# Attention with pair columns exchanged by DMA, a new order of work per engine, and the scan's input normalised by VectorE

## The chip, the cores and the metric

One core of one Trainium2 chip. The metric is device microseconds of one launch; a kernel is timed in several runs and the median stands for it. The core has five engines that run their own instruction streams in program order and wait for each other by semaphores: TensorE (PE in the profile; its weight loads are PEld), VectorE (DVE), ScalarE (ACT), GpSimd (POOL) and SyncE (SP, which here only issues DMAs).

## The reference

`x` is 8 sequences of 512 tokens, 128 features each, all in float32. Four layers with residuals follow each other:

```
x = x + attention(layernorm(x))      # rotary q and k, softmax, decay 0.9^|n-m| on the weights
x = x + ffn(layernorm(x))            # 64 routed experts of 32 hidden units, top 8, and 2 shared of 256
x = x + scan(layernorm(x))           # state = tanh(state * exp(A) + B x), 512 positions, 32 states
x = x + ffn(layernorm(x))            # the same weights again
```

In the attention, q and k are rotated by position: with `rot` the vector in which each pair (even, odd) of features is replaced by (-odd, even), q becomes `q * cos + rot(q) * sin`, where cos and sin carry a scale that grows with the position (for k its inverse). Scores are the products of rotated q and k, without further scaling.

```
x_even = x[..., 0::2]
x_odd  = x[..., 1::2]
rot = stack((-x_odd, x_even), axis=-1).reshape(x.shape)
return x * cos + rot * sin
```

The scan runs over the 512 positions of each sequence, 8 sequences at a time; its drive is the layernormed input times B.

## The kernel before

The residual `res` stays in SBUF for the whole launch: 128 partitions, 4 row tiles, 8 batches, 128 features. The launch is one long list of slots. Each engine walks the same slot numbers in order, and in each slot does what the tables ATTEND, PREPARE, FINISH, SCAN_IN and SCAN_OUT make due there, in the order in which its `stages` function lists it; so the tables set the order of work on each engine, and semaphores alone set the times.

The attention occupies the negative slots, 8 slots per batch. For one batch: VectorE takes mean and variance ("stats", "aggregate"), GpSimd the inverse deviation (`inv_std`, L460), ScalarE writes the normalised batch `xna` ("apply"), TensorE transposes it and ScalarE copies it to `xTa`. TensorE then makes four projections (L888): q, q with the columns of each pair swapped, k, and k swapped. VectorE multiplies each by its table out of PSUM (L672, cos for the plain one, signed sin for the swapped), GpSimd adds the two halves (`rotated`, L476) into qT and kT. Then, for each of four tiles of 128 queries: score tile (L855), maximum (L663), exponential (L542), transposes of the weights (helper L839), decay (L682), output tile (L864). "scale" and "x" put the result on `res`. The values are L892, their copy is L561. During batches 1 to 5 ScalarE and GpSimd split one fifth each of the feed-forward weights into a high and a low part ("split", "split_low").

The positive slots are the feed-forward part, 16 jobs (two layers of 8 chunks) of 20 slots: slot j of a job computes one group of 128 hidden units (first product L934 to L936, silu L587, gating L722 with the spread gates, split into high and low L597 and L524 or L732, second product L909 to L918). "prepare" is the router of a job and its normalisation, some 20 slots ahead of the job; SP copies the gates to HBM (L419) and spreads them back over the partitions (L434). The first chunk is row tile 0 of batches 0 to 3, the second the same tile of batches 4 to 7.

Between the two feed-forward layers the scan is woven in: "scan_in" takes statistics of a finished chunk (VectorE), inverse deviation and normalised `xns` (GpSimd, `ln_apply`, L466), transposes (TensorE, L839 with xns), copy to `xTs`, and the drive `bu`. Its 512 steps alternate between VectorE (L746) and ScalarE (L603). 

SP loads X in 8 pieces, then the projection weights, W1 and W2 whole, and 13 small tensors.

Of the kernel before, what the change touches and what calls it, by code (L numbers as in the profile page):

```python
# [12 lines left out]
P = 128  # L13
# [3 lines left out]
TI = L // P  # L17
NC = 2 * TI
G = NB // 2
# [21 lines left out]
SPLITS = 5  # L41
# [8 lines left out]
for _c in range(NC):  # L50
# [7 lines left out]
ATTEND_SLOTS = 8  # L58
ATTEND_FIRST = -18 - (NB - 1) * ATTEND_SLOTS
ATTEND = {  # L60
    "stats": -10, "aggregate": -9, "nmean": -8, "apply": -7, "transpose": -1,
    "q": 1, "q_swapped": 2, "k": 3, "k_swapped": 4, "values": 5,
    "rotate_q": 2, "rotate_q_swapped": 3, "rotate_k": 4, "rotate_k_swapped": 5, "add_q": 4, "add_k": 6,
    "copy_values": 6, "split": 4, "split_low": 7, "scale": 13, "x": 17,
}
for _i in range(TI):
    ATTEND.update({f"score{_i}": 7 + _i, f"exp{_i}": 8 + _i, f"weights{_i}": 10 + _i, f"decay{_i}": 11 + _i,
                   f"out{_i}": 13 + _i})
FIRST_SLOT, LAST_SLOT = ATTEND_FIRST + ATTEND["stats"] - 1, SLOTS + 10
CONSTANTS = ATTEND_FIRST + 6 * ATTEND_SLOTS + 4  # L70
# [29 lines left out]
def steps_at(s):  # L100
# [19 lines left out]
    "stats": -21, "aggregate": -20, "transpose": -14, "high": -12,  # L120
    "logits": -12, "low": -11, "maxima": -11, "replace": -10, "below_max": -10, "tanh": -9,
    "reciprocal": -8, "choose": -7, "scale": -5, "gateT": -3, "gate_parts": 3,
}
FINISH = {"evacuate": 5, "transpose": 7, "add": 7}
SCAN_IN = {"stats": 8, "aggregate": 9, "transpose": 12, "bu": 14}
# [3 lines left out]
def slot(task, what, c):  # L129
    if task in ("prepare1", "prepare2"):  # L130
        return begin(int(task[-1]) - 1, c) + PREPARE[what]
# [26 lines left out]
for _c in range(NC):  # L158
# [7 lines left out]
    0: (("attend", "score0"), ("attend", "score2")),  # L166
    1: (("attend", "score1"), ("attend", "score3")),
    2: (("attend", "weights0"), ("attend", "weights2")),
    3: (("attend", "weights1"), ("attend", "weights3")),
    4: (("attend", "q"), ("attend", "k")),  # L170
    5: (("attend", "q_swapped"), ("attend", "k_swapped"),
# [5 lines left out]
}  # L177
FILLS = {bank: sorted((slot(task, what, c), n, c) for n, (task, what) in enumerate(SIDE[bank]) for c in range(NC))
# [9 lines left out]
def of_tile(i):  # L188

    return i % 2, 2 + i % 2  # L190
# [6 lines left out]
def program(nc, X, Wqk, Wv, ropes, Dtab, ident, W1, W2, B1, B2, SB2, RW, RB, Acol, BwT, Bb, Ck, CD, DwT,  # L197
            gates, out):
    ctx = ExitStack()
    with ctx:  # L200
# [38 lines left out]
        stats = [sb(f"stats{i}", [P, 4, 6]) for i in range(3)]  # L239
        mv = [sb(f"mv{i}", [P, 4, 2]) for i in range(3)]  # L240
        veps = [sb(f"veps{i}", [P, 4]) for i in range(3)]
        rstd = [sb(f"rstd{i}", [P, 4]) for i in range(3)]
        xn = sb("xn", [P, 4, D])
        xT = sb("xT", [P, 512])
        xns = sb("xns", [P, 4, D])
# [805 lines left out]
```

## Time and profile before

Three runs: 729.42 us median (727.23 to 729.92). The profiled execution took 725.79 us, with a span of 724.0 us from its first to its last instruction, at a mean granted TensorE clock of 0.999 of full speed.

| engine | busy us | share of the span | instructions |
|---|---|---|---|
| TensorE, matmuls | 677.1 | 94% | 2929 |
| TensorE, weight loads | 455.6 | 63% | 2929 |
| VectorE | 510.4 | 70% | 1612 |
| ScalarE | 441.0 | 61% | 1170 |
| GpSimd | 327.6 | 45% | 322 |

Busy is the time in which an instruction of the engine is under way; matmuls overlap in their pipeline, so TensorE's figure is larger than its work. A row of instructions gives the start and the time in us, and in brackets the idle time of the engine before it and who ended it. A row of a wait gives the waiting instruction, the one waited for, the total, the number and the longest.

### The profile page before, as it was taken

How to read it: one execution, taken by the hardware profiler on the slowest of the kernel's cores; microseconds unless marked ns; L12 is line 12 of the kernel's file. 1: busy time of each engine (PE TensorE's matmuls, PEld its weight loads, DVE VectorE, ACT ScalarE, POOL GpSimd, SP SyncE). 2: the span in 40 equal slices, each digit the busy share in tenths (PEclk: the TensorE clock that was granted, in tenths of full speed). 3: DMA queues.
4: the chain of work that ended last, by engine and by line, in shares of the span. 5: the costliest groups of instructions: out<-in, count | busy, mean ns of one | idle time of the engine just before them, and what ended most of it. 6: DMA issues, size and time to landing. Idle time of an engine off the chain costs nothing.

```text
span 724.0 us, 10200 instructions
## 1 busy us (share of the span) xinstructions
PE 677.1 (94%) x2929; PEld 455.6 (63%) x2929; DVE 510.4 (70%) x1612; ACT 441.0 (61%) x1170; POOL 327.6 (45%) x322
## 2 busy tenths in 40 slices
PE   2899999799898989899989999998999999999997
PEld 1566676567665656566656566565756567777774
DVE  2688887585848686968686876878586867586653
ACT  2345443557464767676767657676667673766673
POOL 1353442345555555554554625263526252636342
PEclk9999999999999999999999999999999999999999
DMA  9200000376474746465473729090917483749390
GB/s 313 80 2 1 1 1 2 82 165 148 99 159 89 156 91 146 102 134 116 97 151 89 159 60 202 25 223 13 223 28 176 86 180 83 160 107 205 89 224 16
DMA packets 50400, 81.18 MB, mean 112 GB/s; under 512 B 6052, under 2 KB 14760, under 8 KB 49960
## 3 DMA queue, kind: packets, MB, share of 16 engines
q1 hardware_dynamic: 50056, 79.02, 49.0%
q10 hardware_dynamic: 288, 1.51, 0.5%
q8 instruction: 23, 0.38, 0.2%
q14 instruction: 33, 0.27, 0.1%
HBM read 76.31 MB, written 4.19 MB: 111 GB/s over the span
## 4 chain that ended last, share of the span: by engine, by line
PE 59%; DVE 18%; ACT 9%; POOL 6%; issue 5%; DMA 2%; POOLq 0%; SPq 0%; DVEq 0%
PE bank L918 12%; PE bank L934 6%; PE bank L935 6%; PE bank L936 6%; PE bank L839 5%; DVE hid L722 4%; DVE u L746 4%; PE bank L864 4%; PE bank L855 4%; PE bank L888 3%; ACT st L603 3%; PE bank L915 3%; POOL xns L466 3%; PE bank L909 3%; PE bank L910 3%
## 5 line engine op out<-in xcount | busy, mean ns | idle before, releaser
L524 POOL TENSOR_TENSOR hid_lo<-hid,hid_hi 128x512 fp32r<-128x512 f32 x112 | 143.3, 1280 | 283.2 <-ACT hid_hi L597 277.2
L587 ACT ACTIVATE bank<-bank,b 128x512 f32<-128x512 f32 x256 | 166.9, 652 | 70.7 <-PE bank L936 69.1
L722 DVE TENSOR_TENSOR hid<-bank,spread 128x512 f32<-128x512 f32 x256 | 174.5, 683 | 47.5 <-ACT bank L587 40.4
L918 PE MATMUL bank<-hid,w 128*128 128x512 f32 x366 | 186.5, 591 | 0.0
L934 PE MATMUL bank<-xh,w1l 128*128 128x512 f32 x320 | 177.6, 555 | 1.5 <-DVE hid L722 1.3
L746 DVE SCALAR_TENSOR_TENSOR u<-st,aexp,bank 128x2 f32<-128x2 f32 x512 | 107.6, 210 | 87.3 <-ACT st L603 87.1
L603 ACT ACTIVATE st<-u 128x2 f32<-128x2 f32 x512 | 104.3, 204 | 101.5 <-DVE u L746 100.3
L935 PE MATMUL bank<-xl,w1h 128*128 128x512 f32 x320 | 126.1, 394 | 0.0
L936 PE MATMUL bank<-xh,w1h 128*128 128x512 f32 x320 | 126.0, 394 | 0.0
L934 PEld LDWEIGHTS bank<-xh,w1l 128*128 128x128 f32 x320 | 60.4, 189 | 40.1 <-issue 17.7
L597 ACT CAST hid_hi<-hid 128x512 fp32r<-128x512 f32 x137 | 83.3, 608 | 0.0
L935 PEld LDWEIGHTS bank<-xl,w1h 128*128 128x128 f32 x320 | 60.6, 189 | 29.9 <-issue 25.2
L918 PEld LDWEIGHTS bank<-hid,w 128*128 128x128 f32 x366 | 68.8, 188 | 16.3 <-issue 0.5
L936 PEld LDWEIGHTS bank<-xh,w1h 128*128 128x128 f32 x320 | 60.0, 188 | 13.9
L915 PE MATMUL bank<-hid_lo,w2h 128*128 128x512 f32 x137 | 56.6, 413 | 8.4 <-POOL hid_lo L524 8.0
L909 PE MATMUL bank<-hid_hi,w2l 128*128 128x512 f32 x137 | 55.7, 406 | 0.1
L910 PE MATMUL bank<-hid_hi,w2h 128*128 128x512 f32 x137 | 53.8, 393 | 0.0
L460 POOL TENSOR_TENSOR rstd<-veps,mhalf 128x4 f32<-128x4 f32 x32 | 32.9, 1029 | 45.4 <-DVE veps L654 44.3
L466 POOL TENSOR_SCALAR xn<-res,mv,rstd 128x128 f32<-128x128 f32 x64 | 50.7, 804 | 1.7
L587 ACT ACTIVATE hid<-bank,b 128x512 f32<-128x512 f32 x64 | 43.2, 679 | 12.7 <-PE bank L936 12.5
L915 PEld LDWEIGHTS bank<-hid_lo,w2h 128*128 128x128 f32 x137 | 25.7, 187 | 23.3 <-POOL hid_lo L524 16.9
L864 PEld LDWEIGHTS bank<-v,pd 128*128 128x128 f32 x256 | 32.6, 192 | 9.6 <-issue 9.6
(99 smaller groups left out, 884.3 us busy)
## 6 DMA issues: line engine op xcount, KB each, us to landing
spread<-gates SPq DMA_DIRECT2D x256, 256.0 KB, 9.1
w<-W SPq DMA_DIRECT2D x2, 1280.0 KB, 8.8
res<-X SPq DMA_DIRECT2D x8, 256.0 KB, 7.0
gates<-gateT SPq DMA_DIRECT2D x16, 128.0 KB, 2.2
gateT<-gates SPq DMA_DIRECT2D x16, 128.0 KB, 6.1
out<-res SPq DMA_DIRECT2D x8, 256.0 KB, 9.4
rope<-ropes ACTq DMA_DIRECT2D x1, 1024.0 KB, 5.7
dtab<-Dtab ACTq DMA_DIRECT2D x1, 448.0 KB, 6.6
```

What stands on the lines that cost most here:

```text
L524: nc.gpsimd.tensor_tensor(hid_lo[:, n % NPB], hid[:, n % NSB], hid_hi[:, n % NPB].bitcast(F32), ALU.subtract).then_inc(lo_pool, 1)
L587: nc.scalar.activation(act_out, hid_ps[n % NHP][:], ACT.Silu, bias=b1[:, j:j + 1]).then_inc(silu_ready, 1)
L597: nc.scalar.copy(hid_hi[:, n % NPB], hid[:, n % NSB]).then_inc(hi_ready, 1)
L603: nc.scalar.activation(st[:, c, :, t], u[:], ACT.Tanh).then_inc(st_ready, 1)
L722: nc.vector.tensor_tensor(hid[:, n % NSB], hid_ps[n % NHP][:], spread[:, r // GC % NGB, r % GC], ALU.mult).then_inc(gated_ready, 1)
L746: nc.vector.scalar_tensor_tensor(u[:], before, aexp[:], drive, ALU.mult, ALU.add).then_inc(u_ready, 1)
L909: nc.tensor.matmul(y[:], w2l[:, cols], high, start=(j == 0), stop=False)
L915: nc.tensor.matmul(y[:], w2h[:, cols], low, start=False, stop=(j == NH - 1)).then_inc(used, 1)
L918: nc.tensor.matmul(y[:], w2[:, cols], hid[:, n % NSB], start=(j == 0), stop=(j == NH - 1)).then_inc(used, 1)
L934: nc.tensor.matmul(first[:], w1l[:, cols], xh[q % 2][:], start=True, stop=False)
L935: nc.tensor.matmul(first[:], w1h[:, cols], xl[q % 2][:], start=False, stop=False)
L936: nc.tensor.matmul(first[:], w1h[:, cols], xh[q % 2][:], start=False, stop=True).then_inc(hid_done, 1)
```

## The change

The columns of the projection weights are reordered on the host so that all even features stand in partitions 0 to 63 of the product and all odd ones in 64 to 127; the swapped weights are gone. TensorE makes one projection for q and one for k. ScalarE copies each out of PSUM into `raw`. SP copies the two halves of `raw` crosswise into `turned` by two DMAs each. VectorE multiplies `raw` by cos, GpSimd multiplies `turned` by the signed sin and adds the two. qT, kT, the statistics of the attention and `nmean` get two buffers, the values three.

A batch has 16 slots now, with one slot per engine's step, so that each engine has its own order. The router of the first job has its own table, further ahead. Banks: q and k in 0 and 1, scores in 3 and 4, weights in 2 and 5. The weights W1 and W2 are loaded in five groups, each behind the exchange of a batch; X from batch 3 on is loaded behind the exchange of batch 0. The spread of the first gates waits for the last score tile, its second group for the last batch.

In the scan, VectorE writes `xns` in place of GpSimd, in slot 11 behind the end of a job.

```
-ATTEND_SLOTS = 8
+ATTEND_SLOTS = 16
 ATTEND = {
+    "stats": -22, "aggregate": -22, "rstd": -23, "nmean": -19, "apply": -18, "transpose": -3, "x_turned": -5,
+    "q": -1, "k": 3, "values": -1, "copy_q": 3, "copy_k": 10, "copy_values": 8, "rotate_q": 7, "rotate_k": 11,
+    "turn_q": 10, "add_q": 10, "turn_k": 11, "add_k": 11, "split": 18, "split_low": 46, "score": (33, 33, 42, 45),
+    "maximum": (34, 35, 39, 40), "exp": (32, 33, 41, 44), "weights": (37, 44, 46, 48), "decay": (37, 39, 45, 47),
+    "out": (46, 47, 51, 51), "scale": 50, "x": 52,
 }
+FIRST_PREPARE = {
+    "stats": -59, "aggregate": -54, "normalise": -69, "transpose": -43, "turned": -46, "logits": -39,
+    "high": -49, "low": -13, "maxima": -42, "replace": -41, "below_max": -36, "tanh": -40, "reciprocal": -33,
+    "choose": -25, "scale": -22, "gateT": -19, "gate_copy": -23,
+}
-SCAN_IN = {"stats": 8, "aggregate": 9, "transpose": 12, "bu": 14}
+SCAN_IN = {"stats": 8, "aggregate": 9, "normalise": 11, "transpose": 12, "bu": 14}
...
+PROJECTED, SCORES, WEIGHTS = (0, 1), (3, 4), (2, 5)
...
+            def turn(b):
+                for i in range(2):
+                    sp.wait_ge(emptied[PROJECTED[i]], fills(PROJECTED[i], "attend", "qk"[i], b) + 1)
+                    if b > 0:
+                        sp.wait_ge(qk_ready, 2 * (b - 1) + i + 1)
+                    for half in range(2):
+                        sp.dma_start(turned[half * HALF:(half + 1) * HALF, i],
+                                     raw[(1 - half) * HALF:(2 - half) * HALF, i]).then_inc(turned_in[i], 16)
+            turn(0)
+            for b in range(3, NB):
+                load_x(b)
             for b in range(1, NB):
-                load_x(b)
-            sp.dma_start(w1[:], W1).then_inc(w_split, 16)
-            sp.dma_start(w2[:], W2).then_inc(w_split, 16)
+                turn(b)
+                if b <= SPLITS:
+                    group = weight_group(b - 1)
+                    sp.dma_start(w1[:, group], W1[:, group]).then_inc(w_split[b - 1], 16)
+                    sp.dma_start(w2[:, group], W2[:, group]).then_inc(w_split[b - 1], 16)
+                if b == 2:
+                    sp.wait_ge(consts_ready, 1)
+                    for dst, src in ffn_loads + cd_loads:
+                        sp.dma_start(dst, src).then_inc(w_ffn, 16)
...
                     if n == 0:
-                        sp.wait_ge(split_lo, SPLITS)
                         sp.wait_ge(qk_ready, 2 * NB)
-                        sp.wait_ge(emptied[S1], fills(S1, "attend", "values", NB - 1) + 1)
-                    if n == NR // GC:
+                        sp.wait_ge(filled[SCORES[1]], len(FILLS[SCORES[1]]))
+                    if n == 1:
                         sp.wait_ge(emptied[7], NB)
...
+            def turned_part(b, i):
+                pool.wait_ge(turned_in[i], 32 * (b + 1))
+                nc.gpsimd.tensor_tensor(turned[:, i], turned[:, i], rope[:, 2 * i + 1], ALU.mult).then_inc(turn_step, 1)
             def rotated(b, i):
+                if b > 1:
+                    pool.wait_ge(filled[SCORES[1]], fills(SCORES[1], "attend", "score3", b - 2) + 1)
+                pool.wait_ge(rot_ready, 2 * b + i + 1)
+                pool.wait_ge(turn_step, 2 * b + i + 1)
+                nc.gpsimd.tensor_tensor((qT, kT)[i][:, b % 2], rot[:, i], turned[:, i], ALU.add).then_inc(qk_ready, 1)
...
                 for c in due(s, "scan_in", "aggregate"):
                     inv_std(c, 1)
-                    ln_apply(c, block_of(c), xns, 1)
...
+                for i, what in enumerate("qk"):
+                    for b in due(s, "attend", f"copy_{what}"):
+                        act.wait_ge(filled[PROJECTED[i]], fills(PROJECTED[i], "attend", what, b) + 1)
+                        if b > 0:
+                            act.wait_ge(turned_in[i], 32 * b)
+                            act.wait_ge(rot_ready, 2 * (b - 1) + i + 1)
+                        nc.scalar.copy(raw[:, i], ps[PROJECTED[i]][:]).then_inc(emptied[PROJECTED[i]], 1)
...
-                        nc.vector.tensor_tensor(rot[:, i], ps[bank][:], rope[:, i], ALU.mult).then_inc(emptied[bank], 1)
+                        nc.vector.tensor_tensor(rot[:, i], raw[:, i], rope[:, 2 * i], ALU.mult).then_inc(rot_ready, 1)
...
+                for c in due(s, "scan_in", "normalise"):
+                    dve.wait_ge(rstd_ready[1], c + 1)
+                    for k in range(G):
+                        last = nc.vector.tensor_scalar(xns[:, k], block_of(c)[:, k], mv[1][:, k, 0:1], rstd[1][:, k:k + 1],
+                                                       ALU.subtract, ALU.mult)
+                    last.then_inc(ln_step[1], 1)
```

## Rows read from the trace of the kernel before

**Rows 1.** The page's chain that ended last: shares by line

```profile
PE bank L918 12%; PE bank L934 6%; PE bank L935 6%; PE bank L936 6%; PE bank L839 5%; DVE hid L722 4%; DVE u L746 4%; PE bank L864 4%; PE bank L855 4%; PE bank L888 3%; ACT st L603 3%; PE bank L915 3%; POOL xns L466 3%; PE bank L909 3%; PE bank L910 3%
```

**Rows 2.** Busy us (instructions) per engine from 52 to 66 us, clock, DMA share, GB/s

```profile
52.00:66.00 14.00, 13.83 (x80) 9.59 (x79) 11.69 (x28) 6.63 (x16) 6.15 (x6) 1.00 0.01 2
```

**Rows 3.** Chain of waits in the attention's middle: start, us on the chain, what

```profile
51.82 0.44 PE bank L839 x4
...
54.86 0.86 PE bank L888 x2
...
60.84 0.89 PE bank L864 x8
...
62.17 0.89 PE bank L892 x8
...
66.14 0.86 PE bank L855 x2
...
68.75 0.86 PE bank L888 x2
```

**Rows 4.** Timeline of the attention's start: start, us, engine, line, operation

```profile
12.64 1.11 PE L839 MATMUL bank<-idn,xna 128*128 128x128 f32 x4 [12.64 <-ACT xna L549]
...
14.43 6.42 PE L888 MATMUL bank<-xTa,wqk 128*128 128x512 f32 x8 [0.68 <-ACT xTa L556]
...
16.61 0.69 DVE L672 TENSOR_TENSOR rot<-bank,rope 128x512 f32<-128x512 f32 x1 [2.12 <-PE bank L888]
...
23.04 1.13 PE L855 MATMUL bank<-kT,qT 128*128 128x512 f32 x2 [1.30 <-POOL kT L476]
```

**Rows 5.** Timeline at the first product of the feed-forward part

```profile
135.55 0.47 PE L934 MATMUL bank<-xh,w1l 128*128 128x512 f32 x1
```

**Rows 6.** Single lines: duration in ns min/median/max, first and last start us

```profile
L672 DVE TENSOR_TENSOR rot<-bank,rope x32: 690/691/692, 16.6 to 116.5; 128x512 f32<-128x512 f32 x32
...
L561 ACT COPY v<-bank x8: 585/585/587, 21.8 to 120.3; 128x512 f32<-128x512 f32 x8
...
L476 POOL TENSOR_TENSOR kT<-rot x8: 1262/1277/1280, 21.7 to 117.4; 128x512 f32<-128x512 f32 x8
...
L419 SPq DMA_DIRECT2D gates<-gateT x16: 466/466/473, 135.5 to 682.2; - x16
...
L797 DVE TENSOR_SCALAR den<-th x16: 278/284/490, 127.3 to 672.8; 128x256 f32<-128x256 f32 x16
...
L703 DVE SCALAR_TENSOR_TENSOR nmean<-mv,rstd x8: 151/1225/1229, 10.7 to 93.3; 128x4 f32<-128x4 f32 x8
...
L654 DVE TENSOR_SCALAR veps<-mv x32: 169/170/1189, 9.3 to 653.4; 128x4 f32<-128x4 f32 x32
```

**Rows 7.** DMA issues: number, KB each, median us from issue to landing

```profile
spread<-gates SPq DMA_DIRECT2D x256, 256.0 KB, 9.1
...
gates<-gateT SPq DMA_DIRECT2D x16, 128.0 KB, 2.2
```

**Rows 8.** Timeline of TensorE's waits at the end of the stage

```profile
130.66 0.63 PE L839 MATMUL bank<-idn,p 128*128 128x128 f32 x4 [2.19 <-DVE pd L682]
...
144.52 0.50 PE L915 MATMUL bank<-hid_lo,w2h 128*128 128x512 f32 x1 [2.57 <-POOL hid_lo L524]
...
146.57 0.50 PE L915 MATMUL bank<-hid_lo,w2h 128*128 128x512 f32 x1 [0.39 <-DVE hid_lo L732]
```

**Rows 9.** TensorE's waits in total, and the timeline of the third

```profile
PE bank L839 <- POOL xns L466: 13.3, 8, 2.0
...
PE bank L934 <- DVE hid L722: 1.3, 4, 0.4
...
260.48 3.15 POOL L466 TENSOR_SCALAR xns<-res,mv,rstd 128x128 f32<-128x128 f32 x4
...
261.26 0.68 DVE L722 TENSOR_TENSOR hid<-bank,spread 128x512 f32<-128x512 f32 x1
...
263.69 0.66 PE L839 MATMUL bank<-idn,xns 128*128 128x128 f32 x4 [1.83 <-POOL xns L466]
```

More of the change, by code:

```diff
@@ L54 @@
 SLOTS = NH * len(JOBS)
-ATTEND_SLOTS = 8
-ATTEND_FIRST = -18 - (NB - 1) * ATTEND_SLOTS
+ATTEND_SLOTS = 16
 ATTEND = {
[L61 to L64, printed above, removed]
-}
[L66 to L70, printed above, removed]
+    "stats": -22, "aggregate": -22, "rstd": -23, "nmean": -19, "apply": -18, "transpose": -3, "x_turned": -5,
[3 more added lines that the diff above has]
+    "out": (46, 47, 51, 51), "scale": 50, "x": 52,
+}
+ATTEND_LAST = -1
+ATTEND_FIRST = ATTEND_LAST - max(max(_s) if isinstance(_s, tuple) else _s for _s in ATTEND.values()) - (NB - 1) * ATTEND_SLOTS
+for _what in ("score", "maximum", "exp", "weights", "decay", "out"):
+    ATTEND.update({f"{_what}{_i}": _s for _i, _s in enumerate(ATTEND.pop(_what))})
+FIRST_SLOT, LAST_SLOT = ATTEND_FIRST + min(ATTEND.values()) - 1, SLOTS + 10
+CONSTANTS, CONSTANTS_LOW = ATTEND_LAST + -85, ATTEND_LAST + -64
 def job(half, c):
@@ L130, in slot @@
     if task in ("prepare1", "prepare2"):
+        if job(int(task[-1]) - 1, c) == 0 and what in FIRST_PREPARE:
+            return ATTEND_LAST + FIRST_PREPARE[what]
         return begin(int(task[-1]) - 1, c) + PREPARE[what]
@@ L188, in of_tile @@
 def of_tile(i):
-    return i % 2, 2 + i % 2
+    return SCORES[i % 2], WEIGHTS[i % 2]
 def nth(chunks, q, j):
@@ L236, in program @@
         mhalf = sb("mhalf", [P, 4])
[L239 to L242, printed above, removed]
+        stats = [sb(f"stats{i}", [P, 4, 6]) for i in range(4)]
+        mv = [sb(f"mv{i}", [P, 4, 2]) for i in range(4)]
+        veps = [sb(f"veps{i}", [P, 4]) for i in range(4)]
+        rstd = [sb(f"rstd{i}", [P, 4]) for i in range(4)]
         xn = sb("xn", [P, 4, D])
@@ L277, in program @@
         hid_lo = sb("hid_lo", [P, NPB, 512], F32R)
+        spread = sb("spread", [P, NGB, GC, 512])
         yT = sb("yT", [P, 512])
@@ L295, in program @@
         w_ident = sem("w_ident")
-        w_split = sem("w_split")
+        w_split = [sem(f"w_split{g}") for g in range(SPLITS)]
         w_ffn = sem("w_ffn")
@@ L360, in resid, with ln @@
             return block_of(c).rearrange("p k d -> p (k d)")
+        def ln(i, n):
+            return i if i < 2 else 2 + n % 2
         def behind(s, lag):
@@ L613, in stages @@
                 for i, task in enumerate(("prepare1", "prepare2")):
-                    for c in due(s, task, "transpose"):
+                    for c in due(s, task, "turned"):
                         act.wait_ge(filled[S0], fills(S0, task, "transpose", c) + 1)
@@ L879, in attend @@
                     transpose4(ps[S1], lambda k: xna[:, k]).then_inc(filled[S1], 1)
[L880 removed]
+                for i, what in enumerate("qk"):
                     for b in due(s, "attend", what):
[L882 removed]
+                        bank = PROJECTED[i]
                         if i == 0:
@@ L1004, in tables @@
     angle = np.arange(L, dtype=f)[:, None] * inv_freq[None, :]
-    sign = np.where(np.arange(D) % 2 == 0, f(-1), f(1))[None, :]
     rows = []
     for s in (scale, f(1.0) / scale):
-        rows.append(np.repeat(np.cos(angle) * s, 2, axis=-1).T)
-        rows.append((np.repeat(np.sin(angle) * s, 2, axis=-1) * sign).T)
+        cos, sin = (np.cos(angle) * s).T, (np.sin(angle) * s).T
+        rows.append(np.concatenate([cos, cos]))
+        rows.append(np.concatenate([-sin, sin]))
     ropes = np.ascontiguousarray(np.stack(rows, axis=1), dtype=f)
```

128 lines of the change are left out of this document (65 added, 63 removed).

## The prediction

> **What bounds the kernel now.** The page's chain shares first, then the busy times by stretch, the chain batch by batch, and last TensorE's waits. The reader is to see in the shares by line that matmul lines lead the chain; other engines enter it with the scan's two lines, the gating, and GpSimd's L466 with 3% [rows 1]. By stretch: in 14 us of the middle of the attention stage TensorE is busy 13.83, VectorE 11.69, ScalarE 6.63, GpSimd 6.15 [rows 2]. "Busy" stretches a matmul over its pipeline, so I count TensorE's work by the pitch in the chain [rows 3]: 0.86 for one projection or score tile (two passes), 0.89 for eight small matmuls (the values, or one output tile), 0.44 for four transposes. One batch before has four projections (3.44), four score tiles (3.44), four output tiles (3.56), the values (0.89) and five groups of transposes (2.20): 13.53 us. Its period is 68.75 - 54.86 = 13.89. So 97% of a steady batch is TensorE's work and 0.36 is lost: **TensorE bounds the attention stage**, and work taken off it counts almost whole.
>
> The stage runs from the first transposes at 12.64 [rows 4] to the first product of the feed-forward part at 135.55 [rows 5], 122.9 us. Eight batches are 108.2 of it; 14.7 are idle time at both ends, a cold start (the first eight projection passes take 6.42 [rows 4] where the pitch makes 3.44) and the first chunk's router.
>
> **The change part by part.**
>
> *Projections.* Two of four go: 2 x 0.86 = 1.72 a batch [rows 3], 13.8 us in eight. A batch is then 11.81 us of TensorE. That is a gain only if nobody else needs more:
> - VectorE: 11.69 in 14 us is 11.60 in a period of 13.89 [rows 2]; two of its four rotations go (0.69 each [rows 6]), leaving 10.2.
> - ScalarE: 6.63 plus two copies out of PSUM, taken at the 0.585 of the copy of the values [rows 6]: 7.8.
> - GpSimd: 6.15 plus two multiplications, which the trace does not have; the additions of the same shape took 1.27 [rows 6], so 8.7.
> - SP: four more issues a batch, each taken at the 0.466 of L419 [rows 6]: 1.9.
>
> All stay below 11.81, VectorE by the least.
>
> *The exchange.* A projection now goes: copy (0.585), two issues (0.93), landing, multiplication (1.27), addition. The landing of a transfer between two halves of a tile is in no row. The nearest is the copy of the router's gates, 128 KB, also from 64 partitions of SBUF: 2.2 us median; the other end is the spread of the gates, 9.1 [rows 7]; below, nothing. I take 2.2, the row it is nearest to. In the middle of the stage the order covers it: sorted by their new slots, the projections of batch b+3 stand on TensorE ahead of or just behind the first score tiles of batch b+1, about two periods ahead of their use, and q and k have two buffers. If the landing outgrows that cover, the price is rival 3.
>
> *The start of the stage.* The new waits hold up what is queued behind them: on ScalarE (the copies) the values, the exponentials and the next apply; on GpSimd (the multiplications) the addition, the weight split and the next inverse deviation; on SP (the exchange) the loads of X from batch 3 on, the weight groups and thirteen small loads. Walking the first batch through: q's product is there when the old rotation starts, 16.6 [rows 4]; copy 17.2, issues and landing 20.3. k comes after the values, cold, about 19.7; copy, issues and landing 23.4; multiplication and addition 25.9. TensorE, finishing the third batch's values, starts the first score tile near 26.7 instead of 23.04 [rows 4]. Idle up to there: before 10.4 us less 5.2 of work (one group of transposes, four projections, one of values), 5.2; after 14.1 less 8.3 (three groups, five projections, three of values), 5.8. I add 0.6, and let the 0.36 a batch stand.
>
> *The end of the stage.* The first chunk's router moves about a batch forward, out of the last batch, where TensorE waits 2.19 today for a product that VectorE is late with [rows 8]; in return nothing fills the waits of the last two batches, which have no projections behind them. I take the two as equal, with 3 us to either side. The gates' spread can start when the last score tile is done; behind it TensorE waits 0.39 today [rows 8]. Gain 0.4. The 2.57 that TensorE waits for L524 just before [rows 8] I leave: GpSimd is then normalising the second chunk, which needs the last batch, before and after.
>
> *The banks, the split loads, the second set of statistics.* No work is added but the loads' issues, under a stage whose DMA engines are idle (share 0.01 [rows 2]). Nothing, inside the 3 us above.
>
> *The scan's input.* TensorE waits 13.3 us in eight places for L466 [rows 9]. In the third, GpSimd runs its four instructions for 3.15 from 260.48, VectorE's product of that slot ends at 261.26 + 0.68 = 261.94, and TensorE starts its transposes at 263.69 after a wait of 1.83 [rows 9]. The new slot puts four instructions of VectorE right behind that product; the inverse deviation they wait for is ready before 260.48. Their cost is in no row: the 128x4 operation of this kind (0.17) and the 128x512 rotation (0.69) are the ends, 0.7 to 2.8 for four; as 256 columns of this kind take 0.284 [rows 6], I take 0.85. They end at 262.8, 0.9 earlier than today: 0.9 of 1.83, so 6.5 of the 13.3. Behind them on VectorE waits the next product L722, and for that TensorE waits only 1.3 us in the whole stage today [rows 9]; that slack hides it. Ends: 0 if VectorE's lateness comes back through L722, 13.3 if the input is always there in time.
>
> *An operation held up by its neighbour.* The small product L703 reads two tiles of SBUF; it takes 0.151 at best and 1.225 at the median, the length of one GpSimd operation (1.27) more or less. L654 goes from 0.17 to 1.189. The old rotation, with one operand in PSUM, never leaves 0.69 [rows 6]. The new rotation has both operands in SBUF, so it may lose what L703 loses. I count no loss in the sum, as VectorE has 1.6 us to spare a batch; rival 1 is this loss. The Trainium skill ("SBUF — State Buffer", section "Who interferes with whom") says that VectorE and GpSimd share a pair of ports as an exclusive lock, and that whoever comes second waits for the whole instruction. The trace agrees in L703's 1.225. Nothing in the sum hangs on it.
>
> **The sum.** Against the profiled execution (725.79, with a span of 724.0 and 1.8 outside it): -13.8 + 0.6 - 0.4 - 6.5 = -20.1, so 705.7. That execution lies 3.6 below the median of the runs, 729.4; against the median the forecast is 729.4 - 20.1 = **709**. Its own range is 702 (all 13.3 given back) to 715 (3 us lost at the end of the stage, 3 in the scan's input).
>
> **Rivals.**
> 1. *VectorE becomes the bound of the attention stage.* For: the L703 row, and GpSimd is busy 8.7 of 12. If both new rotations lose what L703 loses, 1.07 each, VectorE has 10.2 + 2.1 = 12.3; it waits 2.3 in 14 us today [rows 2], and with half of that kept a batch takes 13.4. The stage then gains 0.5 x 8 = 4 and not 13.8: **719**. With all of the waits kept, 14.6, it would end at 729. Against: by the new order TensorE has some 1.6 us in hand ahead of the first weights of a batch (score tiles, output tiles and one projection before them).
> 2. *The scan's input gains nothing*, because VectorE passes its lateness on to L722: 709 + 6.5 = **716**. For: VectorE has the scan's steps in the same slots. Against: the 1.3 us above.
> 3. *Slower: the exchange lands late.* GpSimd takes q's multiplication and addition, k's, the split and the inverse deviation in order, 8.7 of a period of 12.2. A landing 3.5 us later than 2.2 fills that gap; from 5.7 on each microsecond of landing is one a batch, as raw and turned have one buffer each. At the spread's 9.1: 3.4 x 8 = 27, so **736**. It turns the sign from a landing of about 8.7. For: the 9.1. Against: that one is four transfers of 256 KB at a time, the gates' copy has idle DMA engines, as the middle of this stage has.
>
> **How the numbers follow.** Forecast 0.61, rival 1 0.18, rival 2 0.14, rival 3 0.07. 0.5% of 729.4 is 3.6 us, about what a measurement of this kernel can tell from no change. Faster by more than that: all of the forecast and of rival 2, 0.13 of rival 1, 0.88. Within it: 0.04 of rival 1. Slower: rival 3 and 0.01 of rival 1, 0.08. The range goes from just under the forecast's own end, 701, to 720, which takes in rival 2 and rival 1 at its price and leaves out the rest of rival 1, rival 3, and a stage that fills its ends better than I see.
>
> **What would show it.** Right: the same score tile of neighbouring batches about 12.2 us apart; the first one near 26.7; the first product near 122; the transfers between halves landing in 2 to 3 us; TensorE's waits for the scan's input near 7 in all, on VectorE. Rival 1: rotations of 1 us or more, and TensorE waiting for VectorE in every batch. Rival 2: TensorE's wait for L722's product grown by as much as the other fell. Rival 3: GpSimd's multiplications waiting for DMA. The forecast is wrong if the period stays over 13, or the first product comes after 128.

## The result and the profile after

The changed kernel takes 720.04 us (median of 4 runs, 717.80 to 720.34), the kernel before beside it 728.33 (4 runs, 725.94 to 729.92): a ratio of 0.9885, with an interval of 0.9859 to 0.9911. It is faster by 8.3 us where 20.1 were forecast, and 720.04 lies just above 720, the upper end of the range that was given. The prediction's sum was made against the profiled execution, and there the gain is 5.9 (725.79 to 719.86; spans 724.0 and 717.9). Most of the difference between 8.3 and 5.9 goes with TensorE's clock: the profiled execution of before ran at a mean of 0.999 of full speed and that of after at 0.994, while executions of before at 0.995 took 727.3 to 728.2.

The first product of the feed-forward part divides the span in two:

| | before | after | difference | forecast |
|---|---|---|---|---|
| attention: start of the span to the first product | 135.55 | 128.43 | -7.1 | -13.2 |
| feed-forward part and scan: first product to the end | 588.45 | 589.47 | +1.0 | -6.9 |

Both halves miss, each by six to eight microseconds. First the steady middle, TensorE's score tiles of neighbouring batches (start, us, line, operation), and the window that answers [rows 2]:

```profile
31.06 3.09 PE L915 MATMUL bank<-kT,qT 128*128 128x512 f32 x4
...
42.29 1.88 PE L915 MATMUL bank<-kT,qT 128*128 128x512 f32 x4
54.10 1.88 PE L915 MATMUL bank<-kT,qT 128*128 128x512 f32 x4
...
77.95 1.88 PE L915 MATMUL bank<-kT,qT 128*128 128x512 f32 x4
92.07 1.88 PE L915 MATMUL bank<-kT,qT 128*128 128x512 f32 x4
...
128.43 0.48 PE L994 MATMUL bank<-xh,w1l 128*128 128x512 f32 x1
```

```profile
52.00:66.00 14.00, 14.00 (x88) 10.51 (x87) 11.81 (x29) 7.49 (x18) 8.44 (x7) 1.00 0.37 99
```

Read the distances: 11.81 from the second batch to the third, which is the forecast's TensorE work of a batch with nothing idle (14.00 busy of 14, where [rows 2] had 13.83). Then look at the four places that do not fit: the first tile at 31.06 (before 23.04 [rows 4], forecast 26.7), 3.09 for four passes that take 1.88 elsewhere, 14.12 from 77.95 (fifth batch) to 92.07 (sixth), and 36.36 from there to the first product, where the sum makes 34.8 (two distances of 12.17 and 10.4).

The start, on VectorE and TensorE, and then its window (the number behind GpSimd's is the granted clock):

```profile
20.50 1.69 DVE L724 TENSOR_TENSOR rot<-raw,rope 128x512 f32<-128x512 f32 x1 [1.18 <-ACT raw L609]
22.11 1.22 DVE L756 SCALAR_TENSOR_TENSOR nmean<-mv,rstd 128x4 f32<-128x4 f32 x1
...
26.17 0.64 PE L899 MATMUL bank<-idn,xna 128*128 128x128 f32 x4 [2.28 <-ACT v L614]
```

```profile
24.00:38.00 14.00, 11.15 (x38) 6.59 (x39) 6.88 (x18) 8.19 (x20) 8.38 (x7) 0.76 0.64 163
```

One rotation takes 1.69 where 0.69 is usual, `nmean` behind it 1.22 where it takes 0.16 alone; the third batch's normalisation follows late, TensorE waits 2.28, and then the clock falls to half (1.2 GHz) for some 7 us. A hold-up need not cost anything: `nmean` takes 1.22 to 1.23 in each of the last four batches too, and from the second batch to the fifth the tiles stay 11.8 to 12.1 apart.

The 14.12 us between the fifth and the sixth batch: VectorE's constants beside GpSimd's split of a weight group, and TensorE behind them:

```profile
82.70 0.57 DVE L760 TENSOR_TENSOR sb2sum<-sb 128x1 f32<-128x1 f32 x1
83.29 1.35 DVE L762 TENSOR_TENSOR b2hl<-b,b2h 64x128 fp32r<-64x128 f32 x1
84.65 1.66 DVE L763 TENSOR_TENSOR cdhl<-cd,cdhl 2x512 fp32r<-2x512 f32 x1
...
84.44 1.32 POOL L538 TENSOR_TENSOR w2l<-w,w2h 128x512 fp32r<-128x512 f32 x1
...
87.13 1.13 PE L924 MATMUL bank<-v,pd 128*128 128x128 f32 x8 [1.62 <-issue]
```

In the last batches the first router stands beside GpSimd's work. Single lines over all 16 routers (ns min/median/max; the first start is the router in the attention stage, and it has the maximum), and the rotation:

```profile
L850 DVE TENSOR_SCALAR den<-th x16: 279/286/1344, 108.0 to 666.6; 128x256 f32<-128x256 f32 x16
L857 DVE SCALAR_TENSOR_TENSOR gate<-th,den x16: 409/419/1437, 114.4 to 669.1; 128x256 f32<-128x256 f32 x16
L724 DVE TENSOR_TENSOR rot<-raw,rope x16: 674/691/1693, 17.2 to 102.8; 128x512 f32<-128x512 f32 x16
```

The transfer between the halves is no part of this; it lands in 2.4 (the row that answers [rows 7]):

```profile
turned<-raw SPq DMA_DIRECT2D x32, 128.0 KB, 2.4
```

In the feed-forward part, TensorE's waits from 150 us on, the answer to [rows 9] (total, times, longest), and what VectorE's new instruction takes:

```profile
PE bank L899 <- DVE xns L884: 8.6, 7, 1.5
PE bank L975 <- POOL hid_lo L570: 6.6, 20, 0.6
PE bank L994 <- DVE hid L775: 1.3, 4, 0.3
```

```profile
L884 DVE TENSOR_SCALAR xns<-res,mv,rstd x32: 335/340/344, 181.7 to 483.7; 128x128 f32<-128x128 f32 x32
```

The waits for the scan's input fell from 13.3 to 8.6, those for the gated chunk stayed at 1.3, and yet nothing came out. In the same stretch of the kernel before, the waits for low parts were 5.4 in 14 places.

### The profile page after: what moved, and what is told of

It reads as the page before. It is cut to its first block, busy times and chain, and to the rows that moved or that the text cites. A ratio compares the mean times of both kernels' runs of the same rounds, so it can differ in the third digit from the quotient of the medians.

```text
span 717.9 us, 10211 instructions
## 1 busy us (share of the span) xinstructions
PE 670.8 (93%) x2897; PEld 451.9 (63%) x2897; DVE 515.0 (72%) x1628; ACT 448.6 (62%) x1186; POOL 324.6 (45%) x306
## 4 chain that ended last, share of the span: by engine, by line
PE 55%; DVE 25%; ACT 10%; issue 6%; POOL 3%; DMA 1%; POOLq 0%; DVEq 0%; ACTq 0%
PE bank L978 12%; DVE hid L775 6%; PE bank L994 6%; PE bank L995 6%; PE bank L996 6%; PE bank L899 5%; DVE u L799 5%; PE bank L975 3%; ACT st L656 3%; PE bank L924 3%; PE bank L969 3%; PE bank L915 3%; ACT bank L640 3%; PE bank L970 2%; POOL hid_lo L570 2%
## 5 line engine op out<-in xcount | busy, mean ns | idle before, releaser
L500 POOL TENSOR_TENSOR rstd<-veps,mhalf 128x4 f32<-128x4 f32 x32 | 34.7, 1084 | 63.8 <-DVE veps L707 62.8
L588 ACT ACTIVATE p<-bank,nmax 128x512 f32<-128x512 f32 x32 | 21.8, 683 | 22.8 <-DVE nmax L716 18.4
```

## The experiments: the attention stage

Theory: single VectorE operations that are held up beside GpSimd cost the start, the fifth batch and the last ones. Rival: VectorE is late because it has too much work. Runs are named by their number (e1 to e12). All versions but e12 were run once; the kernel before, run beside them, took 726.3 to 727.9.

**The constants five slots later.**

```
-CONSTANTS, CONSTANTS_LOW = ATTEND_LAST + -85, ATTEND_LAST + -64
+CONSTANTS, CONSTANTS_LOW = ATTEND_LAST + -85, ATTEND_LAST + -59
```

> The changed kernel with VectorE's three small operations on the offsets put five slots later, behind the fourth score maximum of batch 4, where GpSimd has nothing to do. Theory (a hold-up by GpSimd: they took 0.57, 1.35 and 1.66): they take 0.15, 0.3 and 0.7, the distance of the first score tiles of batches 4 and 5 falls from 14.1 to about 12.3, first product at 126.5. Rival (three operations more on VectorE in that batch, wherever they are): distance stays above 13.5, first product 128.

716.93. The same instructions, now with nothing of GpSimd beside them, and the score tiles around them:

```profile
85.09 0.15 DVE L760 TENSOR_TENSOR sb2sum<-sb 128x1 f32<-128x1 f32 x1
85.26 0.29 DVE L762 TENSOR_TENSOR b2hl<-b,b2h 64x128 fp32r<-64x128 f32 x1
85.56 0.68 DVE L763 TENSOR_TENSOR cdhl<-cd,cdhl 2x512 fp32r<-2x512 f32 x1
...
76.83 1.88 PE L915 MATMUL bank<-kT,qT 128*128 128x512 f32 x4
...
88.64 1.88 PE L915 MATMUL bank<-kT,qT 128*128 128x512 f32 x4
```

3.58 us of VectorE became 1.12 with the work unchanged, and the distance went from 14.12 to 11.81. The hold-up was the cause, and it cost 2.3: in e1, e2 and e6, which leave the constants where they are, the distance is 14.11 to 14.14. The first product comes at 125.38, 3.0 earlier; the rest of that lies at the start, where the half-level stretch lasted 3.41 us in this execution and 6.83 in the changed kernel's.

**The rotation reads PSUM.** ScalarE still copies the projection, but VectorE takes its operand from the bank, so only one of its operands is in SBUF.

```
-nc.vector.tensor_tensor(rot[:, i], raw[:, i], rope[:, 2 * i], ALU.mult)
+nc.vector.tensor_tensor(rot[:, i], ps[PROJECTED[i]][:], rope[:, 2 * i], ALU.mult)
```

> The changed kernel with VectorE's rotation reading the projection from PSUM, behind ScalarE's copy, and not from the copy; TensorE waits for it before it projects the next batch into that bank. Theory (rotations and the small product of the statistics are held up by GpSimd at the start, 1.69 and 1.22, which delays the third batch, lets TensorE wait and its clock fall): all rotations 0.69, first score tile at 29 to 29.8 and not 31.06, the clock perhaps never at half; first product 124 to 127. Rival (the start is set by the exchange and ScalarE's order): first score tile still near 31, first product 128. Batches 1 to 3 stay 11.81 apart in both.

714.38, the first product at 121.33:

```profile
L723 DVE TENSOR_TENSOR rot<-bank,rope x16: 673/691/693, 17.4 to 96.7; 128x512 f32<-128x512 f32 x16
```

```profile
27.93 1.88 PE L914 MATMUL bank<-kT,qT 128*128 128x512 f32 x4
```

No rotation is above 0.693 any more. The first tile starts 3.1 earlier and its four passes take 1.88, so the clock did not fall. But these 3.1 are not the edit's alone. In e2 (below), whose attention stage is that of the changed kernel, the start looks so:

```profile
19.98 0.69 DVE L724 TENSOR_TENSOR rot<-raw,rope 128x512 f32<-128x512 f32 x1 [0.75 <-ACT raw L609]
...
24.65 0.63 PE L896 MATMUL bank<-idn,xna 128*128 128x128 f32 x4 [1.29 <-ACT v L614]
...
27.81 1.88 PE L912 MATMUL bank<-kT,qT 128*128 128x512 f32 x4
```

The same rotation was not held up here, TensorE's wait was 1.29 and not 2.28, the clock stayed up, and the first tile came as early as in e4. Of six executions with both operands in SBUF, three had this rotation at 1.69 (the changed kernel, e1, e3), each with a wait of 1.9 to 2.3 and a half-level stretch behind it and the first tile at 31.0 to 31.2; three had it at 0.69 (e2, e6, e9). In all six with the operand in PSUM (e4, e5, e7, e8, e11, e12) no rotation was held up and the first tile came at 27.6 to 27.9. So at the start the edit saves some 3.2 us that only some executions lose. Against e2's stage, with its first product at 125.52, it is worth 4.2 of the 7.1. It also takes from ScalarE its wait for the rotation; what that adds is not shown apart.

From the sixth batch's first tile, behind the constants, to the first product it is 34.35 us (86.98 to 121.33) where the changed kernel has 36.36 (92.07 to 128.43): the last three batches get 2.0 back. In the first router the `den` of L850 takes 0.278 in e4 where it took 1.344; the `gate` of L857 is still held up (1.486), so its hold-up is no part of these 2.0. The Trainium skill ("SBUF — State Buffer", section "Who interferes with whom") says that a VectorE instruction with at most one input in SBUF, outside the modes that use two ports, does not contend with GpSimd, and that one with two does contend with a GpSimd instruction that reads SBUF; 0.693 against 1.693 agrees.

**Both.**

> The changed kernel with both earlier edits: VectorE's constants five slots later, and the rotation reading the projection's bank and not ScalarE's copy of it. One at a time they brought the first product from 128.43 to 125.38 (the constants) and to 121.33 (the rotation; of that about 3 is a half-clock stretch at the start that this execution did not have). If the two hold-ups lie in different batches they add: first product near 121.33 - 2.3 = 119.0, neighbouring score tiles 11.8 apart through batches 1 to 5, time near 712, or 710.5 without a half-clock stretch at the start of the feed-forward part. Rival: both only move the same lateness of VectorE out of the last three batches, so the second brings nothing once the first is there: first product stays near 121.3, time near 714.

713.04, first product at 119.70: 1.6 beyond the rotation alone, so the two add, if not by the full 2.3, because in e4 the distance across the constants was already 13.51. The stage is now 15.9 shorter than that of before, more than the 13.2 of the forecast. What keeps the time above 712 is in the feed-forward part (below).

**What the half level costs.** Matmuls of 128x128 into an unused bank fill TensorE's wait of 2.28.

```
+if b == 1 and what == "k":
+    for _ in range(24):            # 10 in the second run
+        nc.tensor.matmul(ps[2][:, 0:P], idn[:], idn[:], start=True, stop=True)
```

> The changed kernel with 24 extra matmuls of 128x128 into a bank not yet in use, behind the second batch's key projection, where TensorE waited 2.28 us at 26.17 and the granted clock then fell to its half level (1.2 GHz) for 6.8 us. At four to 0.44 they take 2.64, about the length of that wait. Theory (the wait is what the clock falls after, and the half level costs what the doubled pitches show): the clock stays at its full level there, the first score tile starts at 28 to 28.5 and not 31.06, the first four score passes take half of 3.09, first product near 125.5, time near 717. Rival (the clock falls for another reason, or the half level hides work that waits anyway): the half-level stretch is still there or the first product stays at 128.4 plus the 0.4 that the extra matmuls last beyond the wait, time near 720.

> As e6, but with 10 extra matmuls and not 24: in e6 the 24 took 5.52 us (two passes of 0.115 each), 2.9 beyond the wait that they were to fill, and the clock stayed at its full level; the first product came at 128.26, as in the changed kernel. Ten take 2.3, as long as the wait. Theory (the half-level stretch costs the changed kernel about 3 us, and e6 paid as much in extra matmuls): the clock stays at its full level, the first score tile starts near 28.5 to 29.1, the first product near 125.4, and the time is near 717. Rival (something else, VectorE or the exchange, is late by as much anyway, so that neither the half level nor the extra matmuls cost anything): first product at 128 to 128.5, time near 720.

The 24 gave 722.54, the 10 gave 718.51; the timeline of the 10 and a later window of it:

```profile
20.18 0.69 DVE L724 TENSOR_TENSOR rot<-raw,rope 128x512 f32<-128x512 f32 x1 [0.76 <-ACT raw L609]
...
23.40 2.39 PE L951 MATMUL bank<-idn 128*128 128x128 f32 x20
...
28.76 1.88 PE L915 MATMUL bank<-kT,qT 128*128 128x512 f32 x4
```

```profile
86.00:92.00 6.00, 5.77 (x32) 4.54 (x31) 4.11 (x14) 2.44 (x6) 1.67 (x2) 0.72 0.19 44
```

I had sized the first run wrongly: each matmul makes two passes of 0.115, so the 24 took 5.52 and ran 2.9 past the wait (first tile at 31.99). With the 10 the clock stays up and the first tile is 2.3 earlier than in the changed kernel (31.06 to 28.76). That is not the price of the half level, though: in both runs the rotation at 20.2 to 20.3 took 0.69, before the first extra matmul, and `nmean` came at 20.8 to 20.9 and not at 22.11. e2, with no extra matmuls, kept its clock too and had its first tile another 0.95 earlier. Whether the fill kept the clock stays open. The traces give a price all the same: between 31.06 in the changed kernel and 27.81 in e2 lie 3.25 us; TensorE starts the third batch's transposes 1.5 later (26.17 against 24.65), behind the hold-up, and loses the other 1.7 up to the tile, in the half-level stretch.

A second price stands at the start of the feed-forward part, where TensorE waits 3.1 for the first low part (e8 below). That part has the same code in six executions: it takes 589.4 to 589.6 where no half-level stretch followed (the changed kernel, e3, e9) and 591.1 to 591.5 where one of 3.41 us did (e4, e5, e6). So a stretch of 3.41 costs 1.5 to 2.1.

The end of the stage is only 1.3 earlier in the run with 10, 127.16 and not the 125.4 of the theory, because the clock fell behind the constants' hold-up (0.72 of full speed from 86 to 92, where the changed kernel had kept it). So a half-level stretch follows a wait of TensorE, but not each such wait: the same wait of 1.6 was followed by it in this execution and not in the changed kernel, e1, e2 and e6.

## The experiments: the scan's input and the feed-forward part

**Who normalises.** Theory: VectorE's four instructions make VectorE later. Rival: the gain is given back whoever has the work.

```
-last = nc.vector.tensor_scalar(xns[:, k], block_of(c)[:, k], mv[1][:, k, 0:1], ...)
+ln_apply(c, block_of(c), xns, 1)                        # e1: GpSimd, as before
+nc.vector.memset(xns[:, 0, 0:1], 0.0)                   # e2: nobody; the residual is transposed as it is
```

> The changed kernel with the scan's input normalised by GpSimd again, all else as changed. From the first product of the feed-forward part to the end of the span: 588.5 us before, 589.5 in the changed kernel. Theory A (VectorE's 1.36 us per chunk come back as late gates and late low parts, so this edit is worth nothing or costs): 588.5 within 1, TensorE waiting about 13 for the scan's input again and the waits for low parts of some 0.2 to 0.6 at the end of jobs 3 to 9 gone. Rival (the edit does bring its 4.9 us and something of the attention's edits costs 5.7 in the feed-forward part): 594. First product as in the changed kernel, 128.4.

> The changed kernel without the scan's normalisation: the chunk's residual itself is transposed, VectorE writes one element in its place. It leaves out part of the computation; the time shows what the input costs when no engine has the work. Theory A (what was given back is VectorE's own 1.36 us): the 13.3 us of waits go and nothing comes back, 576 from first product to end. Rival B (a floor: once TensorE comes earlier, the chain product, high part, low part of the split groups becomes late whoever normalises): TensorE's waits for low parts grow beyond the 9.7 of the changed kernel, and the stretch stays at 583 or more.

e1 takes 719.84, as the changed kernel, but by two differences: its first product comes 1.0 earlier, at 127.42, and its feed-forward part is 0.8 longer and holds a half-level stretch behind the first low part that the changed kernel does not (its job 0 lasts 33.95 against 32.37). Without these 1.6 it would be 588.7, an estimate, 0.8 shorter than in the changed kernel. So this part of the change brought nothing. e2, in which nobody normalises the scan's input, takes 711.85, but 2.9 of that gain lie in its attention stage (above). Their waits, e1 first:

```profile
PE bank L893 <- POOL xns L506: 13.2, 8, 2.0
PE bank L969 <- POOL hid_lo L571: 4.8, 13, 0.6
```

```profile
PE bank L972 <- POOL hid_lo L570: 7.6, 21, 0.6
PE bank L896 <- DVE xns L883: 1.8, 5, 0.5
```

Of the 13.2 only 1.8 is left in e2, but the feed-forward part is 6.0 shorter and not 11.4 (590.28 to 584.28; both hold one half-level stretch behind the first low part). So even an input that costs no one anything is worth 6.0, less than the 6.5 that was forecast for VectorE.

**This part alone, in the kernel before.**

> The kernel before with one part of the change alone: VectorE and not GpSimd normalises the scan's input, in the slot that the change gives it; the attention stage is the old one. The prediction had 6.5 us for this part; in the changed kernel it was worth nothing (e1). Theory (the waits that go come back later in the same job as waits for low parts): TensorE's wait for the scan's input falls from 13.3 to about 8.6, its waits for low parts grow by 3 to 5, and the feed-forward part is within 0.8 of the 588.45 of before. Rival (the part is worth what was forecast, and something of the new attention stage, its buffers' places or the order at the seam, takes it away again): feed-forward part 583 to 585. The last jobs without scan work tell one thing more: 32.07 long in the kernel before and 32.34 in every version of the changed one; if they are 32.07 here, the difference belongs to the attention part of the change (the place of its buffers), and if 32.34, to the new instruction or to the chip.

725.64, the feed-forward part 587.77 against 588.45: 0.7 gained. The waits:

```profile
PE bank L845 <- DVE xns L830: 8.7, 7, 1.5
PE bank L921 <- POOL hid_lo L523: 6.5, 19, 0.6
```

The totals say 4.6 gained and 1.1 lost, and hide the rest: a wait of 0.21 that breaks TensorE's pipeline also makes its matmul longer (0.50 where 0.40 is usual). The start of each of the 320 hidden chunks against the same chunk of the kernel before gives nearly all of it: 4.9 gained at slot 13 of eight jobs, 4.6 lost at slots 14, 17, 0 and 2 of the jobs from the second on. In the changed kernel a place of this kind looks so:

```profile
303.06 0.60 ACT L650 CAST hid_hi<-hid 128x512 fp32r<-128x512 f32 x1
303.74 1.29 POOL L570 TENSOR_TENSOR hid_lo<-hid,hid_hi 128x512 fp32r<-128x512 f32 x1 [4.14 <-ACT hid_hi L650]
305.08 0.50 PE L975 MATMUL bank<-hid_lo,w2h 128*128 128x512 f32 x1 [0.21 <-POOL hid_lo L570]
```

GpSimd is not late for want of time: it sat idle for 4.14 until the high part came, and then needs its 1.29. It is the length of the chain of gate, high part and low part that TensorE meets; the wait for the scan's input had covered it.

**Half and half.** As e5, with GpSimd normalising the last four of the eight inputs.

```
+if c >= 4: ln_apply(c, block_of(c), xns, 1)    # GpSimd; VectorE for the first four
```

> As e5, but VectorE normalises only the first four of the eight inputs of the scan (those before its own scan steps begin to fill its slots), GpSimd the other four. In the changed kernel the feed-forward part ran ahead of the kernel before by 1.8 us up to its fifth job and fell behind by 2.3 in the next three; with all eight on GpSimd it neither gained nor lost more than 0.6 after its first job. Theory (VectorE's extra work costs only where the scan's steps fill it): the 1.8 of the first four inputs is kept and the loss of the later ones goes, so the feed-forward part is 1.5 to 2.3 us shorter than that of e5 executed beside it, and TensorE waits near 5 for the first four and 6 for the others. Rival (what is gained at these waits is given back to the chain of hidden activation, high part and low part whoever has the work): no shorter than e5 by more than 0.5.

715.81; feed-forward part 593.03, with one more half-level stretch than e5 (about 1.8: job 7 lasts 43.61 against 41.81 in e1), so 591.2 against 591.4. Theory wrong, rival right: against e1, job by job, 1.7 is gained up to job 2 and given back in jobs 3 to 5 (0.3, 0.8 and 0.7), in the last of which VectorE has nothing of the work any more, and the later four inputs on GpSimd bring nothing back.

**The chain given one slot more.** As e8 (next), with the second product five slots behind the first.

```
-GATE_LAG, HI_LAG, LO_LAG, LAG = 1, 2, 3, 4
+GATE_LAG, HI_LAG, LO_LAG, LAG = 1, 2, 3, 5
-NPB = 4
+NPB = 5
```

> As e8, but the second product of a hidden chunk runs five slots behind its first product and not four, with one more buffer for the hidden chunk and for its parts. Theory (TensorE now runs into the length of the chain first product, activation, gate, high part, low part, whose slack the old wait for the scan's input had given back in each job): the waits for low parts fall from 8.0 in 21 places to under 2, and the feed-forward part goes from 588.6 to 581 to 585. Rival (some engine's rate and not the chain's length is the limit in the jobs with scan steps, VectorE or ScalarE by its chain of steps): the waits only change their place, to the gated chunk or the scan's input, and the feed-forward part stays within 1.5 of 588.6.

707.30; feed-forward part 584.76 against 588.64:

```profile
PE bank L899 <- DVE xns L884: 9.5, 7, 1.6
PE bank L996 <- DVE hid L775: 3.5, 7, 1.1
PE bank L899 <- ACT xT L669: 3.4, 6, 0.6
```

The waits for low parts are gone, all 8.0, and 3.9 us of time (1.4 of them in job 0): the chain was the limit. It is not the only one, as the rival had it: the gated chunk (1.3 to 3.5) and ScalarE's copy of the router's input (3.4) come up behind it.

**The first low part.** In job 0 GpSimd's first low part (hidden chunk 1) stands behind its normalisation of the second chunk of rows; here VectorE makes it, and GpSimd that of hidden chunk 3.

```
+LO_POOL[0], LO_DVE[0] = (3, 5, 7, 10, 12, 15, 17), (0, 1, 2, 9, 14)
```

> As e5, but the low part of the second hidden chunk of the first job is on VectorE and that of the fourth on GpSimd, instead of the other way round. In the changed kernel TensorE waits 3.08 for the former at 137.53, because GpSimd normalises the second chunk of rows first (3.24 from 132.58) and the low part behind it is itself stretched to 1.68; in several executions the granted clock then fell to half for 3.4 us. Theory: that wait nearly goes (under 0.7), with it the half level behind it, and the feed-forward part is 2.4 to 4.5 shorter than that of e5. Rival: the wait moves to the fourth chunk's low part, which GpSimd makes just as late, or to the router of the second chunk: under 1 us gained.

710.39. The wait and the window behind it in e5, then what stands in their place in e8:

```profile
128.81 0.50 PE L976 MATMUL bank<-hid_lo,w2h 128*128 128x512 f32 x1 [3.08 <-POOL hid_lo L570]
```

```profile
128.00:140.00 12.00, 11.19 (x44) 8.60 (x45) 5.57 (x19) 4.96 (x8) 5.77 (x6) 0.86 0.78 157
```

```profile
131.17 0.50 PE L977 MATMUL bank<-hid_lo,w2h 128*128 128x512 f32 x1 [1.36 <-POOL hid_lo L571]
```

```profile
128.00:140.00 12.00, 10.64 (x46) 7.66 (x47) 7.28 (x23) 6.49 (x12) 6.16 (x6) 1.00 0.80 160
```

2.8 shorter: part of the wait moved to the next low part on GpSimd, as the rival said, but the clock stayed up. Against the 589.4 to 589.6 of the executions without a half-level stretch there (above), the wait itself brings 0.8 to 1.0; the rest is the clock's.

**64 bytes.** In e10 the jobs at the end, which have no scan and no wait, are as long as in the kernel before; in every version of the changed one they are 0.27 longer. The changed kernel's fourth set of statistics moves all that follows in SBUF by 192 bytes. As e11, with a filler:

```
+pad = sb("pad", [P, 16])
 xn = sb("xn", [P, 4, D])
```

> As e11, with 64 unused bytes per partition in front of the buffers that follow the statistics. The fourth set of statistics had moved every buffer behind it by 192 bytes, so that the hidden chunk, its parts and the chunk's input, which began at multiples of 128 bytes in the kernel before, began 64 beyond one; with the 64 they are at multiples of 128 again. Theory (that place makes TensorE's passes a little longer where it waits for nothing): the jobs without scan work at the end, 32.31 long in e11, 32.34 in the changed kernel and 32.07 and 32.08 in the kernel before and in e10, are 32.05 to 32.1, the feed-forward part is 1.5 to 2.1 shorter than the 584.8 of e11, and the profiled time is near 705.5. Rival (it is the order of the buffers, or the two kernels' programs, and not these bytes): jobs of 32.3 and a feed-forward part of 584.5 to 585. Against the kernel before, all the edits together should make a ratio near 0.970, below the 0.9885 of the change by itself.

705.43 (median of 5 runs; the kernel before 726.95): ratio 0.9717, interval 0.9702 to 0.9733. Job 13 of the two, from its start to that of job 14 (third pass of a job's first chunk), e11 first:

```profile
601.40 0.39 PE L998 MATMUL bank<-xh,w1h 128*128 128x512 f32 x1
...
633.71 0.39 PE L998 MATMUL bank<-xh,w1h 128*128 128x512 f32 x1
```

```profile
599.79 0.39 PE L999 MATMUL bank<-xh,w1h 128*128 128x512 f32 x1
...
631.89 0.39 PE L999 MATMUL bank<-xh,w1h 128*128 128x512 f32 x1
```

32.31 became 32.10 (before: 32.08), and the feed-forward part 583.19, 1.6 shorter. In all eleven profiles with the shifted buffers this job lasts 32.31 to 32.35, in the three without (before, e10, e12) 32.08 to 32.10. The place of the buffers it is.

## Why the prediction was wrong

Two steps failed. The prediction counted no loss for held-up operations, since VectorE has time to spare in an average batch, and gave the moved constants no price; and it let VectorE's new work in the scan's input be hidden by the slack of one wait, when another was the next in line. The attention missed by 6.1, the feed-forward part by 7.9.

- **What bounds the stage, and the projections (-13.8): right.** The steady period is 11.81, by 0.36 better than the 12.17 of the sum, and VectorE, at 11.81 busy in 14, did not become the bound there. From the first tile to the sixth batch's it took 61.0 where the sum had 5 x 12.17 = 60.9; the 2.3 of the constants ate the better period.
- **The start (+0.6): mis-sized by 4.4.** The walk took the rotation at its best duration and the clock at its full level behind the first passes. The held-up rotation and the half level made 3.25 of it in the profiled execution (31.06 against 27.81 in e2, which has neither); the other 1.1 is the walk's own error. In its idle time before, the terms it names (0.44, 3.44, 0.89) make 4.8 of work and not 5.2, so +0.2 would have stood for +0.6.
- **The end of the stage (+-0): 1.6 to the bad,** inside the 3 that were kept for it. The rotation from PSUM gives 2.0 back there (e4).
- **Banks, loads, constants ("nothing"): the step that had no price.** VectorE's constants were moved to a place beside GpSimd's split of a weight group. The sum had counted their loads and not them; they cost 2.3 (e3).
- **An operation held up by its neighbour ("no loss in the sum"): the right row, and the wrong use of it.** L703's 1.225 was read, its price was asked of the average (1.6 us to spare a batch), and rival 1 was given to both rotations of every batch. Neither is what happened: the median rotation is 0.691 and the period 11.81, so that the 719 of rival 1 lies near the measured time is chance. The loss falls on single operations, in the steady batches too (`nmean`), and it costs where TensorE has nothing in hand: the start, the constants, the last batches. There it counts nearly whole: at the constants 2.46 of VectorE's time were 2.3 of the stage's. e5, rid of the held-up constants and rotations, has a stage 2.7 better than the forecast's. The half level at the start came in the three executions with the held-up rotation and in none of the nine without it; that the longer wait alone brings it is not shown, as waits of 1.6 at the constants and of 3.1 at the first low part were followed by it in some executions and not in others.
- **The exchange: right.** 2.4 against 2.2; rival 3 did not occur. (By its own prices the sign turns at a landing of 8.2; at 8.7 the loss is 3.6.)
- **The scan's input (-6.5): wrong in the step "that slack hides it".** The four instructions took 1.36 and not 0.85, and the wait for the input fell by 4.7 and not 6.5, but that is the smaller part. The sum looked at one wait of TensorE that could take the place of the one removed, L722's, which stayed at 1.3, and not at L915's wait for the low part, which already stood in [rows 8] and was the next in line. Worth 0.7 alone (e10), nothing here (e1), at most 6.0 (e2). Rival 2 had the size, by the wrong wait.
- **The gates' spread (-0.4): right,** the 0.39 is gone; but the wait for L524 ahead of it, left at 2.57, is 3.08 now.
- **Not in the sum at all:** the buffers' place, 1.6.

The signs set out beforehand did their work: the period was under 13, but the first product came after 128, and the waits on VectorE were 8.6 and not 7.

## What to carry to other kernels

Price a hold-up between engines where the bound engine has nothing in hand, at both ends of a stage and at any one-off work, and not by the slack of an average batch; for each such place list what else is under way, and read one operand from PSUM if it can be had. When a wait of the bound engine goes, look for the next wait in the same job among all that it reads, by following the chain of producers back: what is saved is at most the lead which that chain still has. When a buffer is added, keep the address of those behind it.

## What the runs showed of the hardware

- The hold-up takes small operations too: one of 128x1 went from 0.15 to 0.57, one of 64x128 from 0.29 to 1.35, beside GpSimd operations of 1.3; and one with a single input (L850, 128x256) from 0.286 to 1.344. Whether one and the same operation is held up can change from execution to execution: the second rotation took 1.69 in three and 0.69 in three.
- TensorE's clock fell to 1.2 GHz behind waits of 1.6 to 3.1 us, in some executions and not in others, and a stretch of 3.41 us at the start of the feed-forward part cost 1.5 to 2.1; how much of a saved wait is seen depends on it.
- Buffers at 64 bytes beyond a multiple of 128 made a job of 20 hidden chunks without any wait 0.21 to 0.27 us longer, 0.7 to 0.8%. Which of the buffers does it, the passes' inputs or the writers', stays open.
